# Token tiles of a retention and mixture-of-experts layer given out unevenly over the cores

**Profiler page.** How to read it: one execution, slowest core, us unless ns; L and a number is a source line. 1 busy time by engine, 2 the same in 40 slices (tenths; PEclk the granted TensorE clock), 3 DMA queues, 4 the chain that set the end, 5 groups by cost and what they waited for, 6 DMA issues and landing times.

```text
span 1520.0 us, 26049 instructions; the slowest of 8 cores (1483.5 to 1520.0 us)
## 1 busy us (share of the span) xinstructions
PE 1259.6 (83%) x8841; PEld 720.6 (47%) x8841; DVE 749.6 (49%) x1294; ACT 425.2 (28%) x561; POOL 517.0 (34%) x694
## 2 busy tenths in 40 slices
PE   2799898999999999999997279989878865678860
PEld 1355454544455555555553134457655543465320
DVE  1566565666655565656554046323323321232876
ACT  2222222222223435354343021133222211122111
POOL 2355444544542544535434200122121111121642
PEclk9899999999999999999998589999999986799995
DMA  9379897999999687876767899469999999944996
GB/s 174 82 144 177 137 153 142 158 163 160 156 182 198 145 214 189 164 199 132 180 147 150 194 110 125 194 212 338 315 328 323 318 278 282 331 163 152 298 292 204
DMA packets 76448, 304.03 MB, mean 200 GB/s; under 512 B 11280, under 2 KB 29968, under 8 KB 64608
## 3 DMA queue, kind: packets, MB, share of 16 engines
q0 software_dynamic: 31536, 178.18, 58.1%
q1 hardware_dynamic: 44784, 124.18, 25.0%
HBM read 339.65 MB, written 102.30 MB: 291 GB/s over the span
## 4 chain that ended last, share of the span: by engine, by line
PE 50%; DMA 35%; DVE 6%; issue 4%; POOL 2%; ACT 1%; SPq 1%; DVEq 0%; ACTq 0%; POOLq 0%
PE PU L553 25%; DMA xg<-xrow,tix 18%; DMA xt<-x_all 7%; DMA out<-xo 5%; PE PU L564 4%; PE PU L619 3%; PE PU L782 3%; DMA wv_sb<-wv 3%; PE PT L543 3%; PE PU L723 3%; DMA rcb_sb<-rcb 2%; PE PS L723 1%; PE PS L796 1%; PE PO L610 1%; PE PS L574 1%
## 5 line engine op out<-in xcount | busy, mean ns | idle before, releaser
L553 PE MATMUL PU<-wk_sb,xfm 128*128 128x512 bf16 x1024 | 241.6, 388 | 25.4 <-DVE ropeB L985 16.9
L553 PE MATMUL PU<-wv_sb,xfm 128*128 128x512 bf16 x1024 | 235.4, 381 | 15.2 <-DMA wv_sb<-wv 15.2
L416 POOL TENSOR_TENSOR k_tm<-ropeA,ropeB 128x512 bf16<-128x512 f32 x128 | 161.8, 1264 | 160.1 <-DVE ropeB L985 159.8
L782 PE MATMUL PU<-xT,wslot 128*128 128x256 bf16 (+1 forms) x1984 | 173.5, 249 | 2.3 <-ACT comb_fm L920 2.3
L553 PEld LDWEIGHTS PU<-wk_sb,xfm 128*128 128x128 bf16 x1024 | 98.9, 99 | 149.3 <-issue 38.6
L782 PEld LDWEIGHTS PU<-xT,wslot 128*128 128x128 bf16 x1984 | 157.2, 99 | 23.1 <-issue 4.7
L844 ACT ACTIVATE xfm<-PT 128x1024 bf16<-128x1024 bf16 x64 | 65.5, 1023 | 325.8 <-PE PT L543 325.8
L553 PEld LDWEIGHTS PU<-wv_sb,xfm 128*128 128x128 bf16 x1024 | 97.3, 98 | 119.0 <-issue 17.5
L481 POOL DMA_INDIRECT wslot<-st,lix x31 | 31.3, 1008 | 301.9 <-PE PS L796 113.8
L983 DVE TENSOR_TENSOR ropeA<-PU,kcs_sb 128x512 f32<-128x512 f32 x128 | 88.5, 691 | 75.2 <-PE PU L553 74.5
L1290 DVE SCALAR_TENSOR_TENSOR he<-PU,wslot,sil 128x256 bf16<-128x256 f32 (+1 forms) x124 | 51.1, 419 | 138.7 <-ACT sil L943 129.2
(11 more groups left out here) (215 smaller groups left out, 1807.9 us busy)
## 6 DMA issues: line engine op xcount, KB each, us to landing
st<-wpk POOLq DMA_DIRECT2D x48, 1024.0 KB, 15.0
xt<-x_all SPq DMA_DIRECT2D x64, 512.0 KB, 8.5
ydr<-y_sb SPq DMA_DIRECT2D x47, 512.0 KB
qcs_sb<-qcs SPq DMA_DIRECT2D x16, 1024.0 KB, 8.1
xres<-x_all SPq DMA_DIRECT2D x16, 512.0 KB, 5.0
xscr<-xres SPq DMA_DIRECT2D x16, 512.0 KB, 9.9
xo<-xscr SPq DMA_DIRECT2D x16, 512.0 KB
out<-xo SPq DMA_DIRECT2D x16, 512.0 KB
```

The costliest lines, as they stand in the source:

```text
L416: pool.tensor_tensor(k_tm[:, g % 2, hf * 512:(hf + 1) * 512], ropeA[:, n % 2, :], ropeB[:, n % 2, :], ALU.add).then_inc(s["rope_add"], 1)
L553: last = pe.matmul(bank[:, :], xfm[:, g // 2 % 2, c, g % 2 * 128:(g % 2 + 1) * 128], wsb[w][:, c, hf * 512:(hf + 1) * 512], start=(c == 0) ...
L782: last = pe.matmul(PU[n % 3][:, l * 256:l * 256 + nt], w[:, l, c, ic * 128:(ic + 1) * 128], xT[:, k % 2, c, 0:nt], start=(c == 0), stop=(c ...
```

**Timings so far.**

- time, median of 3 runs: 1539.67 us (1537.35 to 1669.45)
- profiled execution: 1521.57 us
- its span on the slowest core, core 3: 1520.0 us
- spans of cores 0, 1, 2: 1500.9, 1489.3, 1494.3 us
- spans of cores 4 to 7: 1510.4, 1488.4, 1483.5, 1508.5 us
- PE busy on core 3: 1259.6 us (83%)
- DVE, POOL, ACT busy on core 3: 749.6, 517.0, 425.2 us
- granted clock of TensorE, mean over core 3's span: 0.932
- moved by DMA on core 3: 304.03 MB

**Reference program.**

```python
# x: (2, 8192, 1024); 16 heads of 64
def attn(x):                      # linear attention with decay, rope on q and k
    retention = einsum('bhsd,bhtd->bhst', q, k) / sqrt(64) * decay_matrix   # causal
    out = einsum('bhst,bhtd->bhsd', retention, v)
    return out * silu(x @ wg.T) @ wo.T
def ffn(x):                       # 16 experts, 2 chosen of 2 of 4 groups, and a shared one
    h = silu(x @ We1 + be1) * (x @ We3 + be3)      # per expert, inner width 512
    y = combine(h @ We2 + be2)
    z = silu(x @ ws1 + bs1) * (x @ ws3 + bs3) @ ws2 + bs2
    return y + z
x = x + layernorm(attn(layernorm(x)))
x = x + layernorm(ffn(layernorm(x)))
```

**Patch.** Own tiles are 19, 17, 15 and 13 by a core's place in its batch, and prefixes 2, 19, 36 and 51 tiles. The counts become a `Plan`; the program holds each engine's instructions four times, once for each plan, and a core reads its place from DRAM into a register and runs the plan of that place. Expert loads become own + 15 (34, 32, 30, 28) and expert tiles 2 x own + 15 (53, 49, 45, 41). The casts are spread anew: three for each prefix tile at place 0, elsewhere two of three prefix tiles from the fourth on; the rest over the own tiles, with own - 5 left behind them.

Buffers sized by 19 tiles need room: the cosine tables are stored once for both halves of a head, the output tiles of the experts move to two places, and the constants `rcf` and `rcb`, which were loaded at the start and behind the last own tile, are both loaded at the last own tile, ahead of the shared expert's weights. The waits for wq and wo move to their first use.

```diff
+SPLIT = ((2, 19), (19, 17), (36, 15), (51, 13))
+ROWS = 64 * 128
+NOX = max(no for _, no in SPLIT)
...
+class Plan:
+    def __init__(self, np_, no):
+        self.NP, self.NO = np_, no
+        self.GT = np_ + no
+        self.NTILE, self.NLOAD = 2 * no + E - 1, no + E - 1
+        self.NS1 = 8 * ((no + 3) // 4)
...
+    def width(self, tb):
+        return 128 * min(4, self.NO - 4 * tb)
+    def casts(self, step):
+        prefix = [3 if self.NP < 4 else int(g > 3 and g % 3 > 0) for g in range(self.NP)]
+        rest = NCAST - sum(prefix) - (self.NO - 5)
+        marks = [sum(prefix[:g]) for g in range(self.NP)]
+        marks += [sum(prefix) + rest * t // self.NO for t in range(self.NO + 1)] + [NCAST]
+        return range(marks[step], marks[step + 1])
...
-            sp.dma_start(out=rcf[:, :], in_=rcf_in[:, :]).then_inc(s["ld_rc"], 16)
...
                 if t == NO - 1:
+                    sp.wait_ge(s["rope_rdy"], q_half(t - 1, 1) + 1)
+                    sp.dma_start(out=rcb[:, :], in_=rcb_in[:, :]).then_inc(s["ld_rc"], 16)
+                    sp.dma_start(out=rcf[:, :], in_=rcf_in[:, :]).then_inc(s["ld_rc"], 16)
...
-            sp.wait_ge(s["w_ev"], 2 * NO)
-            sp.dma_start(out=rcb[:, :], in_=rcb_in[:, :]).then_inc(s["ld_rc"], 16)
...
-                if g >= 3 and g % 3:
-                    cast_next(g // 3 * 2 + g % 3 - 3)
+                for n in p.casts(g):
+                    cast_next(n)
...
-                    cast_next(30 + t)
-                    if t % 4 == 3:
-                        cast_next(46 + t // 4)
+                    for n in p.casts(g)[0:1]:
+                        cast_next(n)
...
                     k_sum(g, 1)
+                    for n in p.casts(g)[1:]:
+                        cast_next(n)
...
-            for n in range(50, 60):
+            for n in p.casts(GT):
                 cast_next(n)
...
+        @block.tensor
+        def _(pe):
+            pe.wait_ge(s["ld_place"], 16)
+            place = pe.value_load(place_sb[0:1, 0:1])
+            for i, plan in enumerate(PLANS):
+                with pe.If(place == i):
+                    tensor_program(pe, plan)
```

More of the change, by code:

```diff
@@ L85, in emptied, with first_tile, ntiles, tile_of @@
[L85 to L103, removed]
+class Plan:
[4 more added lines that the diff above has]
+        self.NS1 = 8 * ((no + 3) // 4)
+        self.NCB = (no + 7) // 8
+    def first_tile(self, k):
+        return 2 * k if k <= self.NO else k + self.NO
+    def ntiles(self, k):
+        return 2 if k < self.NO else 1
+    def tile_of(self, k):
+        return self.first_tile(k + 1) - 1
+    def load_of(self, i):
+        return (i // 2, i % 2) if i < 2 * self.NO else (i - self.NO, 0)
+    def xf(self, g):
+        return (g + self.NP % 2) // 2 % 2, (g + self.NP % 2) % 2
+    def alone(self, t):
+        return t == self.NO - 1 and t % 2 == 0
+    def width(self, tb):
[6 more added lines that the diff above has]
+        return range(marks[step], marks[step + 1])
+    def k_half(self, g, hf):
+        return 2 * g + hf if g < self.NP else 2 * self.NP + 4 * (g - self.NP) + 2 + hf
+    def q_half(self, t, hf):
+        return 2 * self.NP + 4 * t + hf
+    def own_unit(self, t, i):
+        if t >= self.NO:
+            return 4 * self.NP + 8 + 10 * (self.NO - 1) + i - 8
+        return 4 * self.NP + (8 + 10 * (t - 1) if t else 0) + i
+    def emptied(self, u):
+        if u < 4 * self.NP:
+            g, j = u // 4, u % 4
+            return ("rope_rdy", self.k_half(g, j) + 1) if j < 2 else ("v_ev", 2 * g + j - 1)
+        o = u - 4 * self.NP
+        t, i = (0, o) if o < 8 else ((o - 8) // 10 + 1, (o - 8) % 10)
+        if t >= self.NO:
+            t, i = self.NO, i + 8
+        g = self.NP + t
+        if i < 2:
+            return "g_ev", 2 * t + i + 1
+        if i < 4:
+            return "rope_rdy", self.q_half(t, i - 2) + 1
+        if i < 6:
+            return "rope_rdy", self.k_half(g, i - 4) + 1
+        if i < 8:
+            return "v_ev", 2 * g + i - 5
+        return "w_ev", 2 * t + i - 9
@@ L106, in build_nc @@
+PLANS = [Plan(*counts) for counts in SPLIT]
 def build_nc():
@@ L110, in din @@
         return nc.dram_tensor(name, list(shape), dt, kind="ExternalInput").ap()
-    x_all = din("x_all", [PRE + TCORE, D])
+    place_in = din("place", [1, 1], I32)
+    x_all = din("x_all", [ROWS, D])
     w_in = {n: din(n, [D, D]) for n in ("wq", "wk", "wv", "wg", "wo")}
@@ L121, in build_nc @@
     causal_in = din("causal", [128, 128], BF16)
[L122 to L130, removed]
+    kcs_in = din("kcs", [ROWS // 128, 128, 112])
+    qcs_in = din("qcs", [NOX, 128, 3 * D // 2])
+    rcf_in = din("rcf", [128, 400])
+    rcb_in = din("rcb", [128, 424], BF16)
+    out_t = nc.dram_tensor("out", [NOX * 128, D], F32, kind="ExternalOutput").ap()
+    xscr = nc.dram_tensor("xscr", [NOX * 128, D], F32, kind="Internal").ap()
+    xrow = nc.dram_tensor("xrow", [NOX * 128, D], BF16, kind="Internal").ap()
     st = nc.dram_tensor("st", [E * 128, WROW], BF16, kind="Internal").ap()
     sst = nc.dram_tensor("sst", [3, D, D], BF16, kind="Internal").ap()
-    ydr = nc.dram_tensor("ydr", [NTILE * 128, D], F32, kind="Internal").ap()
+    ydr = nc.dram_tensor("ydr", [NTILEX * 128, D], F32, kind="Internal").ap()
     A = Arena(nc)
@@ L137, in build_nc @@
     gateT = A.alloc("gateT", [128, 8, E], BF16)
[L138 to L148, removed]
+    place_sb = A.alloc("place_sb", [1, 1], I32, align=32)
+    mhalf = A.alloc("mhalf", [128, 1], F32, align=32)
+    wts = A.alloc("wts", [128, NOX, 2], F32, align=32)
+    posi = A.alloc("posi", [128, 2 * NOX], I32, align=32)
+    lix = A.alloc("lix", [128, NLOADX], I32, align=32)
+    tix = A.alloc("tix", [128, NTILEX], I32, align=32)
+    Xln2_fm = A.alloc("Xln2_fm", [128, 8, NOX * 128], BF16)
     attn_base = A.off
@@ L171, in build_nc @@
     S_bf = A.alloc("S_bf", [128, 8, 128], BF16)
[L172 to L180, removed]
+    bn1 = A.alloc("bn1", [128, 2, 2, 6], F32, align=32)
+    mv1 = A.alloc("mv1", [128, 4, 2], F32, align=32)
+    rn1 = A.alloc("rn1", [128, 4, 3], F32, align=32)
+    bn2 = A.alloc("bn2", [128, 2, 6], F32, align=32)
+    mv2 = A.alloc("mv2", [128, 2], F32, align=32)
+    rn2 = A.alloc("rn2", [128, 3], F32, align=32)
+    bn3 = A.alloc("bn3", [128, 2, 6], F32, align=32)
+    mv3 = A.alloc("mv3", [128, 2], F32, align=32)
+    rn3 = A.alloc("rn3", [128, 3], F32, align=32)
+    qcs = A.alloc("qcs_sb", [128, 2, 3 * D // 2], F32)
     def over(name, shape, dtype, at):
@@ L191, in build_nc @@
     ws3_sb = over("ws3_sb", [128, 8, D], BF16, 48 * KB)
-    h_sh = over("h_sh", [128, 8, TCORE], BF16, 64 * KB)
-    wslot = [over("wslot0", [128, WROW], BF16, 96 * KB),
-             over("wslot1", [128, WROW], BF16, 96 * KB + SLOT),
+    HB = 64 * KB
+    SB = HB + NOX * 2 * KB
+    h_sh = over("h_sh", [128, 8, NOX * 128], BF16, HB)
+    wslot = [over("wslot0", [128, WROW], BF16, SB),
+             over("wslot1", [128, WROW], BF16, SB + SLOT),
              over("wslot2", [128, WROW], BF16, 32 * KB),
@@ L197, in build_nc @@
     be2s = over("be2s", [E + 1, D], BF16, 32 * KB + SLOT)
-    comb_fm = over("comb_fm", [E + 1, TCORE], BF16, 34 * KB + SLOT)
-    acc = over("acc", [128, 3, D], F32, 96 * KB)
-    xo = over("xo", [128, 3, D], F32, 108 * KB)
+    comb_fm = over("comb_fm", [E + 1, NOX * 128], BF16, 34 * KB + SLOT)
+    acc = over("acc", [128, 3, D], F32, SB)
+    xo = over("xo", [128, 3, D], F32, SB + 12 * KB)
     yg = nc.alloc_sbuf_tensor_at("yg", [128, 4, 2, D], F32, offset=nc.lookup_mloc(Xln2_fm).addr)
-    A.off = attn_base + 96 * KB + 2 * SLOT
-    y_sb = A.alloc("y_sb", [128, 4, D], F32)
+    A.off = max(attn_base + SB + 2 * SLOT, nc.lookup_mloc(qcs).addr)
+    y_sb = [A.alloc("y_sb0", [128, D], F32)]
+    y_sb += [nc.alloc_sbuf_tensor_at(f"y_sb{i}", [128, D], F32,
+                                     offset=nc.lookup_mloc(Xln2_fm).addr + SLOT + (i - 1) * 4 * KB) for i in range(1, 4)]
+    assert SLOT + 12 * KB <= NOX * 2 * KB
     he = A.alloc("he", [128, 2, 4, 256], BF16)
@@ L208, in build_nc @@
     rn4 = A.alloc("rn4", [128, 3, 3], F32)
[L211 to L215, removed]
+    A.off = attn_base + SB
+    lg_s, pr_s, sc_s, sk_s, val_s, oh1_s, oh2_s = [A.alloc(n, [128, NOX, E], F32)
+                                                   for n in ("lg", "pr", "sc", "sk", "val", "oh1", "oh2")]
@@ L216, in build_nc @@
+    mb_s = A.alloc("mb", [128, NOX, E], BF16)
+    c16_s = A.alloc("c16", [128, 5, NOX], F32)
+    g64_s = A.alloc("g64", [128, 8, 4 * NOX], F32)
+    cnt_s = A.alloc("cnt", [128, E, NOX], F32)
+    ee = A.alloc("ee", [128, E, E], F32)
     e16 = A.alloc("e16", [128, 15, E], F32)
     one1 = A.alloc("one1", [128, 2], F32)
[L218 to L221, removed]
@@ L232, in build_nc @@
-    rc_i128, rc_tv = rcb[:, 0:128], rcb[:, 128:160]
-    ones_sq, upper = rcb[:, 160:288], rcb[:, 288:416]
+    posf_s = A.alloc("posf", [128, 2 * NOX], F32)
+    prow_s = A.alloc("prow", [128, 2 * NOX], I32)
```

(166 more changed lines are left out.)

210 lines of the change are left out of this document (93 added, 117 removed).

**After the run.** Faster: a run takes 5.3% less time than it did.

The changed kernel took 1452.97 us (median of 4 runs, 1449.91 to 1455.42) against 1538.51 us; the ratio is 0.9466 with a 95% interval of 0.9411 to 0.9522.

The account below looks back on a forecast made before the run. The slowest core sets the span, bound by TensorE through the shared stage, then by transfers. Place 3's stage terms give -129 us, earlier constants -10, branching +5: -134 from 1540, about 1406 us, range 1365 to 1455.

Parts of the forecast that it names:

- prefix: Place 3's prefix stage: three prefix tiles more at 8.3 us each, +25 us.
- own tiles: Place 3's own stage: three own tiles less at 23.8 us each, -71 us.
- tail behind them: Chain behind the own stage, held 28 us by constants: asking for them earlier saves only 10 us.
- shared: Place 3's shared projections, 112 us before: shorter by 3/16, -21 us.
- experts: Place 3's expert stage, 390 us before and hanging on transfers: three of 31 expert loads less, -38 us.
- final: Place 3's final stage, 127 us before and hanging on transfers: three of 16 tiles less, -24 us.
- start: Reading the place and branching into a plan: new, priced by no row, 5 us allowed.
- a cast at most 11.3 us of the core's engines: DMA price per weight cast, from 30 casts in the 398 us prefix stage at a share of 0.85.
- the four places come out nearly level: Spans of all places: place 0 about 1380 us, just under place 3's 1386, so stalls on one show at once.
- Place 0 was forecast at about 1380 us: Place 0's span: 800 us before the experts, then 34/31 of 390 and 19/16 of 127 us.
- The strongest way to no gain: Place 0's casts move one behind another at 15.0 us: 1527 us, 1545 measured; chance of within 2%: 0.05.
- The offset of 20 us: Whole kernel: measured time stood 20 us above the profiled span, so the forecast started from 1540 us.

**Why the prediction was right in direction and too large.**

The prediction gave 1406 us, 134 less than before; measured were 1453, some 85 less. It took place 3 as the one that ends last, at a span of 1386 us, with places 0 and 1 level with it or below; in fact place 1 ends last, at 1453.4 us.

**The place with the long prefix came out as forecast, in part by luck.** The forecast for place 3 was a span of 1386 us; it has 1379.8 and 1375.5. Term by term on core 3, against core 3 before: prefix +23 us (forecast +25), own tiles -62 (-71), tail behind them -18 (-10), shared -9 (-21), experts -65 (-38), final -26 (-24), start +17 (+5); the sum is -140 against -134. Five terms were off by 8 to 27 us, and the sum is near only because they cancel. The shared stage was scaled by tiles, but with 13 tiles its last block is 128 tokens wide, and there a matmul of 128 columns takes 219 ns where one of 512 takes 379. And expert loads were counted by their slots, 28 of 31, while slots without an expert move nothing: the bytes of the software queue give 19 loads of weights at 3.15 MB where core 3 had 26 before (151.42 MB less 67.1 for 64 casts and 24.4 for the token gathers is 59.9; before, 178.18 less 67.1 and 29.1 is 82.0).

**The main cause of the shortfall: places 0 and 1 lie on one pair of cores (0 and 1, 4 and 5) and slow each other's transfers.** The step that failed was to price each place alone: a cast at most 11.3 us of the core's engines, taken from a kernel in which the neighbour was no busier than oneself, and from it "the four places come out nearly level". Place 1, which was not worked out, reached its experts at 886 us: its own tiles took 29.4 us, not 24.4, 84 us in all. With 21 of the 60 casts left out on the core beside it and nothing changed on its own, the same stage took 421 us in place of 499, and the kernel 1378 us, about 0.91 of the time before in place of 0.95; there place 3 sets the end. The same transfers thus kept place 1's DMA engines busy for 392 us (0.93 x 421) beside the lighter neighbour and for 479 us (0.96 x 499) beside the heavy one. With 21 casts cut on every core the kernel took 1343 to 1347 us. With the places put on other neighbours, and every transfer kept, place 1's stage fell to 471 us while place 2, the new neighbour of place 0, took 23 us longer in its own.

The Trainium skill's page "HBM Reference", section Specifications (TRN2), states that the two cores of a pair share the memory's bandwidth of about 716 GB/s, about 358 each when both stream. An estimate by the sizes of the issued transfers: a cast reads 2048 KB and writes 1024, an own tile moves 2616 KB; place 1's 38 casts and 17 tiles are 165 MB in 499 us, 331 GB/s, place 0's 40 and 19 are 177 MB in 516 us, 342 GB/s, together 673. With 19 casts in place 0's own stage, place 1's 165 MB in 421 us and place 0's 111 MB in 470 us are 392 + 235 = 627 GB/s, and place 1 was hardly slowed. The trace agrees with the page in that the neighbour decides. Both sums stay below the page's 716, though, and that it is the memory that runs full, and not another part that the pair shares, no run here shows.

**The rest of places 0 and 1.** Place 0 was forecast at about 1380 us and took 1422.7 and 1427.8, so it too ends behind place 3, and place 1's 84 us alone are not the whole shortfall. Its 800 us before the experts held (787), but its own tiles took 27.2 us, not 24.4, 52 us in all; beside place 2 it took 14 us less, but no run gave it a light neighbour with all its casts, so that these 52 us are the pair's too is likely and not shown. What it missed by lies behind its own tiles: the expert and final stages were scaled by slots and tiles, 428 and 151 us; measured were 469 and 166. It loads weights 32 times, by the bytes of its software queue, where the core whose 390 us were scaled did so 26 times: 19 tiles give an expert 304 tokens on average, more than two tiles of 128.

**The strongest way to no gain**, casts that move one behind another at 15.0 us each, did not come: place 0 began its experts at 787 us, and not after the 948 that this would take.

**The offset of 20 us** that the prediction added from span to time was not one: time and span agree within 2 us in the profiled executions of both kernels (1521.57 and 1520.0 before, 1454.97 and 1453.4 after). It came from comparing one execution before with the median of others. In spans the forecast of 1386 was 67 us too short, not 47.

**What brought the gain**: with the split undone and all else kept the kernel took 1515.41 us, ratio 0.9956; so the 5% are the split's.

**What to carry to other kernels.**

When work is divided unevenly, price a core together with its neighbour in the pair: two transfer-heavy cores side by side slowed each other here, and placing them beside lighter ones gave some 2% (0.9245 of the time before, not 0.9466) with the same program on every place. A DMA share near 1 is not proof that a core's own engines are the limit; the same transfers ran at 163 GB/s with a share of 0.96 and at 192 GB/s with 0.93, so read GB/s beside the share and ask what the neighbour moves. Asking for the late table earlier on SyncE's queue moved most of the wait to other transfers: the own stage of place 1 went only from 499 to 491 us.

**What had not been expected of the hardware.**

Passing over a plan costs microseconds. GpSimd's chain at the start of the changed kernel on core 3, whose plan is the last of four (start, length, what):

```profile
2.97 3.59 issue
...
6.61 5.49 issue
...
12.14 5.48 issue
...
17.74 0.10 POOL mhalf L473
```

Each plan that is passed over takes 3.6 to 5.5 us, in which GpSimd waits for nothing that the profile shows; GpSimd begins its own work at 17.7 us, and the first prefix tile begins at 65 us, not 48. On core 0, which passes over none, GpSimd begins at 3.0 us and the first prefix tile at 46. The Trainium skill's page "Advanced Engine Details and Errata", section Control Flow Timing, gives about 108 ns for a compare and branch; the measured gaps are some 30 to 50 times that, and no run here shows what fills them.

The weights that an expert stage moves depend on the tokens: cores 1 and 5 run the same plan and differ by three loads of weights, 9.45 MB in the software queue, and by 11 us in the expert stage (406 and 417 us). That the loads make the 11 us was not tested. DMA queues of the changed kernel, on core 1 and then on core 5:

```profile
q0 software_dynamic: 32128, 179.76, 64.8%
```

```profile
q0 software_dynamic: 32128, 189.21, 65.2%
```
